# Four column-packed fp32 matmuls split into two pairs around a score tile, in a four-stage attention kernel

## The chip, the cores and the metric

The kernel runs on one core of a Trainium2 chip. The metric is device time in microseconds (us) of one execution, as the median of several runs; lower is better. One execution is also profiled; its trace gives the start and the duration of every instruction of TensorE (PE for its matmuls, PEld for its weight loads), VectorE (DVE), ScalarE (ACT), GpSimd (POOL), of SyncE's queue (SP, which issues most DMAs), and every DMA landing.

## The reference

Sixteen sequences of 512 tokens with 256 features, 16 heads of 16 features, go through four blocks. Each adds to x an attention over the layer-normalised x.

```
x = x + attn_a(layernorm(x))     # causal
x = x + ffn(layernorm(x))        # "split": tokens are in one of two classes, keys of the own class only
x = x + attn_b(layernorm(x))     # rotary, all keys
x = x + ffn(layernorm(x))        # "split" again
# each: softmax(q k^T * scale, masked) v, then an output projection
```

The core of every block is, for each sequence and head, a 512 x 512 matrix of scores, its row maxima, its exponentials, and the product of the exponentials with the values.

## The kernel before, in words

**Stages.** The four blocks are four stages, one after the other: causal, split, rotary, split. A split stage begins with a pass that finds the classes. In a stage the 16 sequences ("batches" B) are worked off in turn, by one `body` per batch, two bodies to a turn of the hardware loop.

**Slots.** A body has 16 slots. The order in each slot is written out by hand for every engine; nothing is scheduled by a planner. Per slot TensorE does, in this order:

- `scores_t` (L1158, bf16): two matmuls of 512 columns into one of two PSUM tiles `scores_t`, the transposed scores of one head and one half of the keys. ScalarE takes the exponential (L974) into `probs`. In the causal stage the matmuls are 512, 384, 256 and 128 columns wide for the key tiles 0 to 3, and one of 128 columns adds the mask.
- `max_tile(0)`, `max_tile(1)` (L1127, bf16): scores for the row maxima of a head that comes six slots later, 512 columns each, into one of two PSUM banks `scores`. VectorE reduces each bank (L704). A tile waits until the tile two before it has been reduced.
- the turns of place 0 (see below), then `scores_t` again, then `max_tile(2)`, and in a split stage in slots 1, 5, 9 and 13 four matmuls for the register tokens (L1141).
- `output_sums` (L1179, fp32): for one group of four heads and one key tile kt, `values` (32 columns a head) is the stationary operand and `probs` streams 512 columns (causal: 512, 384, 256, 128 for kt 0 to 3). Each head's result goes to 32 of the 128 partitions of the PSUM bank `o_ps`. A fp32 matmul is two instructions here, so one `output_sums` is eight. Slots 2 to 5 hold kt 0 to 3 of group 0, and so on; slots 0 and 1 finish the last group of the batch before.
- `max_tile(3)`, then the turns of place 1.

**Turns.** The small work between (list `TURNS`) shares one PSUM bank `turn_ps`: for the next batch the transposes of x ("xt", slot 1), the projections ("qk", in slots 2, 3 and 4; "qk", 3 is place 0 of slot 3) and the values ("v", slots 8 and 9); for the current one the shift rows ("sh": minus the row maxima of a group of heads, "sh", 2 in place 1 of slot 6), the output transposes and the output projection.

**The stacks of the next batch.** `q_stack` and `k_stack` hold q and k as three bf16 parts, one above the other. ScalarE takes the projections out, GpSimd splits k and VectorE splits q (`prepare`, L469 to L473; in VectorE's order q's steps stand in slots 3 to 6), and SyncE issues 12 DMAs of 128 KB for k and then 12 for q (L531). In the last step VectorE makes q's lowest part in slot 6, place 1. The two stacks are double buffered. From slot 10 on, `max_head` returns heads of the next batch, so `max_tile(0)` of slot 10 waits for all 24 DMAs.

**The shift rows.** After the turn "sh", VectorE copies it (L783) and ScalarE issues a small DMA into `q_stack` (L994, after its first exponential of the next slot). `scores_t` of slot 8 needs the one of group 2, issued in slot 7.

In the last batch of a stage there is no next batch, and the slots from 10 on have no `max_tile`.

Of the kernel before, what the change touches and what calls it, by code (L numbers as in the profile page):

```python
# [36 lines left out]
G = 4  # L37
NG = H // G
# [48 lines left out]
def finish_turns(kind):  # L87
    return ([("og", 3)] + ([("xo", 3)] if kind == SPLIT else [])
            + [("ot", 0), ("ot", 1), ("out", 0), ("out", 1)])
# [4 lines left out]
def chunks_of(slot):  # L94
    g, c, pair = slot // G, slot % G // 2, slot % 2
    return [(G * g + 2 * pair + i, c) for i in range(2)]


def values_of(slot):

    n = slot - 2
    return (0, n // T, n % T) if n >= 0 else (-1, NG - 1, T + n)


def turns_of(kind, b, slot, place=None):


    first, second = TURNS.get(slot, ([], []))
    turns = first + second if place is None else (first, second)[place]
    return [t for t in turns if b + t[1] < NB and (t[0] not in ("ex", "xo") or kind == SPLIT)]  # L110


def max_head(b, slot):

    h = slot + AHEAD
    off, h = (0, h) if h < H else (1, h - H)
    return (off, h) if b + off < NB else None


def key_start(kind, kt):  # L120

    return kt * P if kind == CAUSAL else 0


def chunk_offset(kind, kt):

    return (L - key_start(kind, kt - 1)) if kt % 2 else 0
# [92 lines left out]
def steps_of(per_body, first=None, last=None):  # L220

    out = []
    for s, kind in enumerate(STAGES):
        if first:
            out += [(s, 0) + lab for lab in first(kind)]
        for b in range(NB):
            out += [(s, b + off) + lab for off, lab in per_body(kind, b)]
        if last:
            out += [(s, NB - 1) + lab for lab in last(kind)]
    return out  # L230


def hybrid_blocks(nc, x_in, w, consts, out):
    ctx = ExitStack()
    with ctx:
# [6 lines left out]
        def sem(name):  # L242
            return ctx.enter_context(nc.semaphore(name))
# [112 lines left out]
        exp_done = Count(sem("exp_done"), steps_of(*chunks))  # L356
        pv_done = Count(sem("pv_done"), steps_of(*tiles))
# [747 lines left out]
        def _(pe):  # L1105
# [5 lines left out]
            def max_tiles(B, h, tiles, slot_in_group):  # L1111

                kind = STAGES[B.s]
                if h == 0 and 0 in tiles:
                    q_in.wait(pe, B)
                    k_in.wait(pe, B)
                r = score_rows(kind, False)
                q, k = q_stack[B.n % 2], k_stack[B.n % 2]
                for t in tiles:

                    max_done.wait_earlier(pe, B, 2, h, t)
                    if t == 0 and slot_in_group is not None:

                        xmax_exp.wait(pe, *slot_in_group)
                    n = (t + 1) * P if kind == CAUSAL else L
                    bank = sm[sm_full.position(B, h, t) % 2]
                    last = nc.tensor.matmul(bank[:, 0:n], q[0:r, h, t * P:(t + 1) * P], k[0:r, h, 0:n],  # L1127
                                            start=True, stop=kind != CAUSAL)
                    if kind == CAUSAL:
                        last = nc.tensor.matmul(bank[:, t * P:(t + 1) * P], ident_b[:, :], causal_qk[:, :],  # L1130
                                                start=False, stop=True)
                    last.then_inc(sm_full.sem, 1)

            def extra_tile(B, g):

                qx_done.wait(pe, B)
                max_done.wait_earlier(pe, B, 2, "extra", g)
                bank = sm[sm_full.position(B, "extra", g) % 2]
                for i in range(G):
                    h = G * g + i  # L1140
                    last = nc.tensor.matmul(bank[XW * i:XW * (i + 1), :], qx[B.n % 2][0:SHIFT, h, :],  # L1141
                                            k_stack[B.n % 2][0:SHIFT, h, :], start=True, stop=True)
                last.then_inc(sm_full.sem, 1)

            def scores_t(B, h, c, i):

                kind = STAGES[B.s]
                if h % G == 0 and c == 0:
                    shift_in.wait(pe, B, h // G)
                if kind == ROTARY and B.n == 0 and h == 0:  # L1150
                    pe.wait_ge(masks_cleared, 2)
                q, k = q_stack[B.n % 2], k_stack[B.n % 2]

                exp_done.wait_earlier(pe, B, 2, h, c)
                for kt in (2 * c, 2 * c + 1):
                    q0 = key_start(kind, kt)
                    off = chunk_offset(kind, kt)
                    last = nc.tensor.matmul(st[i][:, off:off + L - q0], k[0:ROWS, h, kt * P:(kt + 1) * P],  # L1158
                                            q[0:ROWS, h, q0:L], start=True, stop=kind != CAUSAL)
                    if kind == CAUSAL:  # L1160
                        last = nc.tensor.matmul(st[i][:, off:off + P], ident_b[:, :], causal_kq[:, :],  # L1161
                                                start=False, stop=True)
                last.then_inc(st_full.sem, 1)

            def output_sums(B, g, kt):


                kind = STAGES[B.s]
                exp_done.wait(pe, B, G * g + G - 1, kt // 2)
                if g == 0 and kt == 0:  # L1170

                    turn_free.wait(pe, B, "v", 1)
                if kt == 0 and (g or B.n):

                    o_taken.wait(pe, B + (0 if g else -1), (g - 1) % NG)
                q0, off = key_start(kind, kt), chunk_offset(kind, kt)

                for h in range(G):
                    last = nc.tensor.matmul(o_ps[VW * h:VW * (h + 1), q0:L], values[B.n % 2][:, kt, G * g + h, :],  # L1179
                                            probs[kt // 2][:, h, off:off + L - q0], start=kt == 0, stop=kt == T - 1)  # L1180
                last.then_inc(pv_done.sem, 1)

            def turn(B, k, i):
                kind = STAGES[B.s]
# [63 lines left out]
            def body(B):  # L1248

                kind = STAGES[B.s]  # L1250
                for slot in range(H):
                    m = max_head(B.n, slot)
                    after_extra = (B, slot // G) if kind == SPLIT and slot % G == 2 else None

                    def max_tile(t):
                        if m:
                            max_tiles(B + m[0], m[1], [t], after_extra)

                    def turns(place):
                        for k, off, i in turns_of(kind, B.n, slot, place):  # L1260
                            turn(B + off, k, i)

                    (h0, c), (h1, _) = chunks_of(slot)
                    off, g, kt = values_of(slot)
                    scores_t(B, h0, c, 0)
                    max_tile(0)
                    max_tile(1)
                    turns(0)
                    scores_t(B, h1, c, 1)
                    max_tile(2)  # L1270
                    if kind == SPLIT and slot % G == 1:
                        extra_tile(B, slot // G)
                    if B.n + off >= 0:
                        output_sums(B + off, g, kt)
                    max_tile(3)
                    turns(1)

            def finish(B):
                for kt in (T - 2, T - 1):
                    output_sums(B, NG - 1, kt)  # L1280
                for k, i in finish_turns(STAGES[B.s]):
                    turn(B, k, i)

            n_class = 0
            for s, kind in enumerate(STAGES):
# [4 lines left out]
                if kind == SPLIT:  # L1290
# [24 lines left out]
                    nc.tensor.transpose(turn_b2, rows[:, P:2 * P], ident_b[:, :]).then_inc(c_rt, 1)  # L1315
                    n_class += 1
                run_stage(pe, s, first, body, finish)


# [64 lines left out]
```

## Time and profile before

| | us |
|---|---|
| median of 3 runs | 7547.63 |
| lowest, highest | 7531.68, 7548.84 |
| the profiled execution | 7531.68 |
| its span, first to last instruction | 7529.9 |

The profile page gives busy times of each engine over the span, the chain of work that ended last, and the groups of instructions with their idle time before and what released it. The trace answers for one stretch: a timeline, waits, and busy time by window. The mean granted clock of TensorE in this execution was 0.829 of full speed.

### The profile page before, as it was taken

What the parts mean: (1) busy time and instruction counts of PE and PEld (TensorE: products, weight loads), DVE (VectorE), ACT (ScalarE), POOL (GpSimd) and SP (SyncE); (2) the same over time, 40 slices, a digit from 0 to 9 for tenths busy, and PEclk for the clock granted to TensorE, in tenths of its full rate; (3) what the DMA queues carried; (4) which work ended last, traced back from release to release, by engine and by line L of the source; (5) the groups of instructions that cost most, each with busy time, mean ns of one, the idle gap of its engine ahead of it and who ended that gap; (6) DMA issues with size and microseconds to landing.
All of it is one profiled execution on the core that took longest, in us unless ns stands there. A gap on an engine that the chain in (4) does not pass through costs nothing.

```text
span 7529.9 us, 96865 instructions
## 1 busy us (share of the span) xinstructions
PE 5107.5 (68%) x29700; PEld 2295.1 (30%) x29700; DVE 3829.5 (51%) x7928; ACT 2670.8 (35%) x3522; POOL 1117.0 (15%) x539
## 2 busy tenths in 40 slices
PE   3666666675477777777567666576664477887778
PEld 1333333343233333333222222222233133333333
DVE  3444444444355555555455455454544355655555
ACT  1333233231144444444233333333331244444444
POOL 0111010107201011101011011110118011110000
PEclk7888888887688889889778888787877699889889
DMA  3333333321133232233232322323210322222331
GB/s 55 45 48 46 50 51 46 50 41 43 31 47 52 46 48 45 46 51 49 31 41 35 46 38 41 44 32 45 38 38 31 43 49 45 47 48 50 52 47 38
DMA packets 344304, 333.50 MB, mean 44 GB/s; under 512 B 26292, under 2 KB 343608, under 8 KB 343864
## 3 DMA queue, kind: packets, MB, share of 16 engines
q1 hardware_dynamic: 301368, 292.16, 26.5%
q10 hardware_dynamic: 42496, 35.66, 1.5%
q8 instruction: 254, 4.16, 0.2%
q14 instruction: 186, 1.52, 0.1%
HBM read 90.64 MB, written 33.69 MB: 17 GB/s over the span
## 4 chain that ended last, share of the span: by engine, by line
PE 42%; SPq 22%; DMA 14%; DVE 9%; issue 6%; POOL 4%; ACT 2%; DVEq 0%; ACTq 0%; POOLq 0%
SPq L531 21%; DMA q_stack<-parts 13%; PE o_ps L1179 9%; PE scores L1127 9%; PE scores_t L1158 6%; PE turn_ps L1208 5%; PE turn_ps L1237 3%; DVE neg_max L704 3%; PE scores_t L1307 2%; PE turn_ps L1228 1%; PE turn_ps L1232 1%; PE turn_ps L1203 1%; PE turn_ps L1224 1%; DVE xn L680 1%; DVE bn L664 1%
## 5 line engine op out<-in xcount | busy, mean ns | idle before, releaser
L704 DVE TENSOR_REDUCE neg_max<-scores 128x1 f32<-128x512 f32 (+3 forms) x4096 | 2506.1, 635 | 2847.1 <-PE scores L1127 1986.3
L974 ACT ACTIVATE probs<-scores_t 128x1024 f32<-128x1024 f32 (+2 forms) x2048 | 1916.7, 947 | 2617.7 <-PE scores_t L1158 1867.9
L1127 PE MATMUL scores<-k_stack,q_stack 98*128 98x512 bf16 (+4 forms) x4096 | 1528.2, 403 | 1243.5 <-DMA q_stack<-parts 897.9
L1158 PE MATMUL scores_t<-q_stack,k_stack 100*128 100x512 bf16 (+3 forms) x4096 | 1296.2, 392 | 693.8 <-DMA q_stack<-shift_rows 640.4
L1127 PEld LDWEIGHTS scores<-k_stack,q_stack 96*128 96x128 bf16 (+1 forms) x4096 | 414.2, 101 | 2726.8 <-DVE neg_max L704 1316.9
L1179 PE MATMUL o_ps<-probs,values 128*32 128x512 f32 (+1 forms) x8192 | 1112.8, 619 | 0.6 <-ACT probs L974 0.6
L595 POOL TENSOR_SCALAR var_eps<-mean_var 128x4 f32<-128x4 f32 x64 | 14.6, 229 | 4753.9 <-DVE mean_var L671 4672.4
L1158 PEld LDWEIGHTS scores_t<-q_stack,k_stack 100*128 100x128 bf16 x4096 | 391.8, 103 | 1023.2 <-issue 831.6
L1034 ACT COPY att_t<-turn_ps 128x512 f32<-128x512 f32 x128 | 74.9, 585 | 790.4 <-PE turn_ps L1232 790.4
L641 POOL TENSOR_TENSOR att<-att_t,minus_half 128x64 f32 (+1 forms) x32 | 337.6, 10552 | 75.8 <-DVE att_t L906 75.8
L1179 PEld LDWEIGHTS o_ps<-probs,values 128*32 128x32 f32 x8192 | 180.6, 113 | 340.9 <-issue 276.0
L1130 PE MATMUL scores<-causal_qk,ident_b 128*128 128x128 bf16 x1024 | 238.3, 238 | 0.0
L469 POOL TENSOR_TENSOR parts<-qk_f,parts 128x1024 bf16<-128x1024 f32 x60 | 127.6, 2127 | 711.0 <-ACT parts L1018 489.6
L1161 PE MATMUL scores_t<-causal_kq,ident_b 128*128 128x128 bf16 x1024 | 211.8, 232 | 0.0
L1018 ACT ACTIVATE qk_f<-turn_ps 128x512 f32<-128x512 f32 x192 | 114.6, 597 | 270.9 <-PE turn_ps L1208 270.9
L1307 PE MATMUL scores_t<-wq_class,xn_t 128*128 128x256 f32 x512 | 177.0, 519 | 35.4 <-ACT xn_t L1092 35.4
L1298 PE MATMUL scores_t<-ident,xn 128*128 128x128 f32 x256 | 62.8, 426 | 192.8 <-DVE xn L889 180.3
L981 ACT COPY out_sums<-o_ps 128x512 f32<-128x512 f32 x256 | 149.1, 583 | 117.2 <-PE o_ps L1179 117.1
L1203 PE MATMUL turn_ps<-ident,xn 128*128 128x128 f32 x512 | 94.0, 313 | 125.4 <-DVE xn L680 122.2
L793 DVE TENSOR_TENSOR x_res<-turn_ps,x_res 128x512 f32<-128x512 f32 x128 | 88.5, 691 | 160.3 <-PE turn_ps L1237 160.3
L1228 PE MATMUL turn_ps<-values,x_probs_both 128*8 128x32 f32 x4096 | 163.9, 204 | 6.4 <-DVE att L738 4.5
L1228 PEld LDWEIGHTS turn_ps<-values,x_probs_both 128*8 128x8 f32 x4096 | 146.2, 97 | 64.3 <-issue 26.8
(133 smaller groups left out, 5370.8 us busy)
## 6 DMA issues: line engine op xcount, KB each, us to landing
k_stack<-parts SPq DMA_DIRECT2D x768, 128.0 KB
q_stack<-parts SPq DMA_DIRECT2D x768, 128.0 KB
x_new<-x_after SPq DMA_DIRECT2D x80, 512.0 KB, 11.1
x_after<-x_res ACTq DMA_DIRECT2D x48, 512.0 KB, 2.9
x_res<-x_after SPq DMA_DIRECT2D x48, 512.0 KB, 4.2
x_new<-x SPq DMA_DIRECT2D x16, 512.0 KB, 17.8
x_res<-x SPq DMA_DIRECT2D x16, 512.0 KB, 3.9
out<-x_res ACTq DMA_DIRECT2D x16, 512.0 KB, 2.9
```

What stands on the lines that cost most here:

```text
L531: sp.dma_start(tile[B.n % 2][row:row + 8, :, :], parts[:, first_tile + j, part, :]).then_inc(here, 16)
L641: nc.gpsimd.tensor_tensor(inv_norms[:, here], norms[:, here], minus_half[:, :], ALU.pow).then_inc(c_inv, 1)
L704: nc.vector.tensor_reduce(neg_max[:, h % G, t:t + 1], bank[:, 0:n], AX.X, ALU.max, negate=True).then_inc(max_done.sem, 1)
L974: nc.scalar.activation(probs[c][:, h % G, 0:n], st[i][:, 0:n], ACT.Exp).then_inc(exp_done.sem, 1)
L1127: last = nc.tensor.matmul(bank[:, 0:n], q[0:r, h, t * P:(t + 1) * P], k[0:r, h, 0:n], start=True, stop=kind != CAUSAL)
L1130: last = nc.tensor.matmul(bank[:, t * P:(t + 1) * P], ident_b[:, :], causal_qk[:, :], start=False, stop=True)
L1158: last = nc.tensor.matmul(st[i][:, off:off + L - q0], k[0:ROWS, h, kt * P:(kt + 1) * P], q[0:ROWS, h, q0:L], start=True, stop=kind != CAUSAL)
L1179: last = nc.tensor.matmul(o_ps[VW * h:VW * (h + 1), q0:L], values[B.n % 2][:, kt, G * g + h, :], probs[kt // 2][:, h, off:off + L - q0], s ...
L1208: last = nc.tensor.matmul(turn_ps[:, :], weight[:, kt, m * P:(m + 1) * P], xn_t[:, kt, :], start=kt == 0, stop=kt == KT - 1)
L1228: last = nc.tensor.matmul(turn_heads[0:8, h, :], x_probs_t[:, kt, XW * h:XW * h + 8], values[B.n % 2][:, kt, G * i + h, :], start=kt == 0, ...
L1237: last = nc.tensor.matmul(turn_ps[:, j * D:(j + 1) * D], att_t[:, kt, t * P:(t + 1) * P], wo[kind][:, kt, :], start=kt == 0, stop=kt == KT ...
L1307: last = nc.tensor.matmul(st[0][:, D * t:D * (t + 1)], xn_t[:, kt, t * P:(t + 1) * P], wq_class[:, kt, :], start=kt == 0, stop=kt == KT - 1)
```

## The change

`output_sums` gets an argument `half`. Half 0 does the first two heads of the group and keeps the three waits; half 1 does the other two and carries the one semaphore increment. In a slot `max_tile(3)` now stands between the halves: before the change the order was sums of four heads, tile 3; now it is sums of two heads, tile 3, sums of the other two heads. In `finish` the two halves follow each other directly. No matmul is added or removed, and nothing changes on the other engines.

```
-            def output_sums(B, g, kt):
+            def output_sums(B, g, kt, half):
                 kind = STAGES[B.s]
-                exp_done.wait(pe, B, G * g + G - 1, kt // 2)
-                if g == 0 and kt == 0:
+                if half == 0:
+                    exp_done.wait(pe, B, G * g + G - 1, kt // 2)
+                if g == 0 and kt == 0 and half == 0:
                     turn_free.wait(pe, B, "v", 1)
-                if kt == 0 and (g or B.n):
+                if kt == 0 and half == 0 and (g or B.n):
                     o_taken.wait(pe, B + (0 if g else -1), (g - 1) % NG)
                 q0, off = key_start(kind, kt), chunk_offset(kind, kt)
-                for h in range(G):
+                for h in (2 * half, 2 * half + 1):
                     last = nc.tensor.matmul(o_ps[VW * h:VW * (h + 1), q0:L], ...)
-                last.then_inc(pv_done.sem, 1)
+                if half:
+                    last.then_inc(pv_done.sem, 1)
...
                     if B.n + off >= 0:
-                        output_sums(B + off, g, kt)
+                        output_sums(B + off, g, kt, 0)
                     max_tile(3)
+                    if B.n + off >= 0:
+                        output_sums(B + off, g, kt, 1)
                     turns(1)
...
             def finish(B):
                 for kt in (T - 2, T - 1):
-                    output_sums(B, NG - 1, kt)
+                    for half in range(2):
+                        output_sums(B, NG - 1, kt, half)
```

## Rows read from the trace of the kernel before

**Rows 1.** The page: engines' busy time, the chain's shares, the group of L1179.

```profile
PE 5107.5 (68%) x29700; PEld 2295.1 (30%) x29700; DVE 3829.5 (51%) x7928; ACT 2670.8 (35%) x3522; POOL 1117.0 (15%) x539
...
PE 42%; SPq 22%; DMA 14%; DVE 9%; issue 6%; POOL 4%; ACT 2%; DVEq 0%; ACTq 0%; POOLq 0%
...
L1179 PE MATMUL o_ps<-probs,values 128*32 128x512 f32 (+1 forms) x8192 | 1112.8, 619 | 0.6 <-ACT probs L974 0.6
```

**Rows 2.** Waits, whole span: waiter, releaser, total us, times, longest.

```profile
PE scores L1127 <- DMA q_stack<-parts: 897.9, 64, 52.3
PE scores_t L1158 <- DMA q_stack<-shift_rows: 640.4, 66, 11.9
PE scores L1127 <- DVE neg_max L704: 297.5, 317, 5.8
...
DVE neg_max L704 <- PE scores L1127: 1986.3, 1091, 46.5
```

**Rows 3.** L1179 alone in stretches of 0.1 us; (x) counts matmuls in flight.

```profile
2627.30:2627.40 0.10, 0.10 (x4) 0.09 (x8) 1.00 0.16 36
...
2627.70:2627.80 0.10, 0.10 (x8) 0.00 (x0) 1.00 0.00 0
```

**Rows 4.** Timeline of TensorE, split stage: start us, duration us, instructions.

```profile
2626.93 0.38 PE L1127 MATMUL scores<-k_stack,q_stack 98*128 98x512 bf16 x1
2627.24 1.06 PE L1179 MATMUL o_ps<-probs,values 128*32 128x512 f32 x8
2628.23 0.39 PE L1127 MATMUL scores<-k_stack,q_stack 98*128 98x512 bf16 x1
2628.46 0.60 PE L1232 MATMUL turn_ps<-ident,att 128*128 128x128 f32 x4
```

**Rows 5.** Timeline, causal stage: an `output_sums` of 384 columns and tile 3.

```profile
1004.23 0.85 PE L1179 MATMUL o_ps<-probs,values 128*32 128x384 f32 x8
...
1005.02 0.39 PE L1127 MATMUL scores<-k_stack,q_stack 96*128 96x512 bf16 x1
```

**Rows 6.** Timeline of TensorE, one split batch: slots 3, 8 and 10.

```profile
2566.49 1.88 PE L1208 MATMUL turn_ps<-xn_t,wk_split 128*128 128x512 f32 x4
...
2601.80 1.03 PE L1158 MATMUL scores_t<-q_stack,k_stack 100*128 100x512 bf16 x2 [10.30 <-DMA q_stack<-shift_rows]
...
2620.40 0.77 PE L1127 MATMUL scores<-k_stack,q_stack 98*128 98x512 bf16 x2 [4.60 <-DMA q_stack<-parts]
...
2623.23 1.48 PE L1179 MATMUL o_ps<-probs,values 128*32 128x512 f32 x8
2624.65 0.39 PE L1127 MATMUL scores<-k_stack,q_stack 98*128 98x512 bf16 x1
```

**Rows 7.** Timelines of GpSimd, SyncE's and ScalarE's queues: split, last row causal.

```profile
2569.67 2.13 POOL L469 TENSOR_TENSOR parts<-qk_f,parts 128x1024 bf16<-128x1024 f32 x1 [17.89 <-ACT parts L1018]
...
2576.50 9.75 SPq L531 DMA_DIRECT2D k_stack<-parts  x12
...
2589.23 20.77 SPq L531 DMA_DIRECT2D q_stack<-parts  x12
...
2588.03 0.62 ACTq L994 DMA_DIRECT2D q_stack<-shift_rows  x1
...
1059.07 24.99 SPq L531 DMA_DIRECT2D q_stack<-parts  x12
```

**Rows 8.** Waits of TensorE from slot 10 to slot 3: split, then rotary.

```profile
PE scores L1127 <- DVE neg_max L704: 1.6, 1, 1.6
PE turn_ps L1203 <- DVE xn L680: 1.0, 1, 1.0
...
PE scores L1127 <- DVE neg_max L704: 5.4, 1, 5.4
```

**Rows 9.** Waits on the stacks by stage: split 2100 to 3600, causal, rotary.

```profile
PE scores L1127 <- DMA q_stack<-parts: 105.9, 15, 10.8
...
PE scores L1127 <- DMA q_stack<-parts: 256.3, 15, 20.0
...
PE scores L1127 <- DMA q_stack<-parts: 245.7, 14, 20.6
```

**Rows 10.** Busy by window behind the wait of slot 8: PE, PEld, DVE, ACT, POOL, clock.

```profile
2601.80:2606.00 4.20, 4.20 (x38) 2.42 (x39) 1.69 (x5) 1.02 (x1) 0.00 (x0) 0.50 0.57 83
```

## The prediction

> **What bounds the kernel now.** I read the page first: TensorE is busy for 68% of the span, and the chain that ended last runs 42% through it and 36% through SyncE's queue and DMAs [rows 1]. Then the waits: TensorE stands still 898 us for the stacks of the next batch and 640 us for shift rows, ten or more us at a time, and only 298 us for VectorE's reductions [rows 2]. VectorE in turn waits 1986 us for score tiles [rows 2]; that is the wait which an earlier tile 3 could shorten, but VectorE is 51% busy and is fed by a TensorE that is never waiting for it long.
>
> Then one batch in order of time. "qk", 3 (slot 3) starts at 2566.49 [rows 6]; ScalarE's copy of it releases GpSimd at 2569.67, and k's first DMA is issued at 2576.50, q's first at 2589.23 [rows 7]. TensorE meanwhile reaches slot 8, waits 10.3 us for shift rows, reaches slot 10 and waits 4.6 us for q's stack, until 2620.40 [rows 6]. So a batch is a ring of two parts. From "qk", 3 to slot 10 the DMAs set the time, and TensorE has slack. From slot 10 through slots 15, 0, 1, 2 to "qk", 3 of the next body TensorE itself sets it.
>
> **What a half costs.** During an `output_sums` four matmuls are in flight, then eight for a moment while the second pass of each head takes over from the first, then four again [rows 3]. The four heads stream side by side, each into its own 32 columns; the eight instructions take two passes, not eight. From 2627.24 to tile 3 at 2628.23 are 0.99 us [rows 4]; eight one after the other would be four times that. A half of two heads still has two passes of 512 columns. It leaves half the array idle and takes as long as the whole did. Half 0 therefore delays tile 3 as much as before, and half 1 is added time.
>
> The price of one: the step from a score tile to the sums is 0.31 (2626.93 to 2627.24), the sums 0.99, while tile 3 to the next full-width matmul is 0.23 [rows 4]. With half 1 behind tile 3 the slot grows by 0.31 + 0.99 - 0.23 = 1.07 us. Where the clock is low the passes double: behind the wait of slot 10 the sums took 1.42 [rows 6].
>
> The causal stage has narrower sums. The one of 384 columns took 1005.02 - 1004.23 = 0.79 us [rows 5]. With 0.99 for 512 that is 0.20 per 128 columns and 0.19 fixed; the step in (0.31 against 0.23) makes the fixed part of an added half 0.27.
>
> The Trainium skill, TensorEngine Tiling (Array Packing), Key Properties, says that a change of tiling mode drains TensorE, and this change doubles such crossings. The trace agrees in kind: 0.31 against 0.23 on the way in. Without any drain the price would be the two passes alone, 4 x 0.20 = 0.80 us, and the sum below, over its 570 uncovered halves, about 150 us smaller; by the row it is 1.07 [rows 4].
>
> **Where it lies.** 16 `output_sums` in a body, but not all count.
>
> Slots 3 to 9 (seven of them) lie beside the DMAs. k's DMAs start from "qk", 3 through GpSimd alone. q's are issued 12.7 us after k's in the split stage, and this moment does move: VectorE's last step stands in slot 6, behind three or four added halves, so 3 to 4 us later. I cost this at nothing, since the queue is backed up: the 12 DMAs of q took SyncE 24.99 us where they followed k's at once (causal) and 20.77 us where they began later (split) [rows 7]; what is late at the start is caught up by the end. The shift rows of slot 7 were issued at 2588.03 and let slot 8 go at 2601.80, 13.8 us later [rows 7, 6], queued behind k's data; issued 4 us later they meet less in front of them. So slot 8 starts at about the same time or up to 4 us later, and slot 10's wait takes the difference. The cover: 105.9/15 = 7.1 us a batch in slot 10 in the split stage, 17 in the causal and 17.5 in the rotary one [rows 9], besides slot 8's ten. The added work there is 7 x 1.07 = 7.5 us, of which slots 3 to 7 come out of slot 8's wait first. If that cover were gone, the bound is 7.5 us more a batch.
>
> Slots 10 to 15 and 0 to 2 (nine) lie on TensorE's path: 9 x 1.07 = 9.6 us. Off this goes what TensorE waits there anyway behind a half 1. In slot 0 it waits 1.6 us for VectorE, in slot 1 1.0 us for the normalised x [rows 8]; VectorE starts what these wait for after tile 3, which comes no later than before, so each wait gives up to 1.07. I take 2.2 with small ones. Net 7.4 us a split batch. In the rotary stage slot 0 waits 5.4 us [rows 8], and may leave the clock low; I add 0.8 for halves at low clock: 8.2. Causal: slots 10 to 15 and 0 to 2 stream 3072 columns, 24 x 0.20 + 9 x 0.27 = 7.2, plus 0.5 for low clock behind slot 10's 17 us, less 2.2: 5.5.
>
> The sum, with 15 passages from batch to batch in a stage. The last batch has no DMAs to hide seven halves and slot 2 of the first comes on top, 8 in all; its slots from 10 on have no tile between the halves and cost nothing.
>
> - causal: 15 x 5.5 + 6 = 88 (the seven last halves are 16 x 0.20 + 7 x 0.27 = 5, slot 2 one more)
> - split, twice: 15 x 7.4 + 8 x 1.07 = 120, so 240
> - rotary: 15 x 8.2 + 8.6 = 132
>
> Together 460 us, on 7531.7 of the profiled execution: 7992. That execution is 16 us under the median, so I say 8000. The pass for the classes has no such code.
>
> From below: halves of 0.80 with no fixed part, 5.0 x 45 + 2.6 x 15 + 23 = 287, so 7820. From above: nothing hidden. All 1112.8 us of the group [rows 1] come once more: 8640. I stand near the first since the row of the DMA queue speaks for cover, and the place of the waits for no more than that.
>
> **The rivals.**
>
> *The stacks come late too.* If q's DMAs or the shift rows land as much later as VectorE and ScalarE let them go, 3 to 4 us of every batch more are on the path: 60 x 3.8 = 230, so 8230. For it: slot 8 went 13.8 us after ScalarE's issue [rows 6, 7], which may be a fixed lag. Against: 24.99 against 20.77. Slot 10 would tell.
>
> *More is swallowed.* Shorter waits in slots 8 and 10 may leave the clock up. Behind slot 8's wait it stood at 0.50 for 4.2 us [rows 10], some 2 us lost each time; saving one such stretch in most of the 30 split batches and a larger part of the slot edges gives 100 to 150 less: 7870.
>
> *It all disappears in the DMA waits.* They are 1538 us in all [rows 2], more than the 1113 that could be added. Then 7548, no change. Against: the waits stand in slots 8 and 10, and nine of 16 halves come behind them; in a split batch TensorE has no wait above 1.6 us there [rows 8].
>
> *Faster.* If the cost of a group went with its instructions, a half would be 0.5 us, TensorE's total would stay, and tile 3 would come 0.5 us sooner. The 317 waits on reductions [rows 2] could give 0.5 each, 160 us: 7390. This decides if a pair takes under about 0.6 us, since the crossings cost 0.1 to 0.2 a slot. Against: four in flight, in two passes [rows 3].
>
> **How the numbers follow.** The likeliest (0.60) is 8000, by itself 7900 to 8110. Late stacks 0.16, more swallowed 0.15, no change 0.04, faster 0.04, something above 8300 0.01. Within 0.3% (23 us), about what a measurement can tell here, is no change. Slower holds 0.92. The range 7830 to 8240 leaves out the two cases below and the far top, about 1 in 10 with the edges 2 in 10.
>
> **What would show it.** In the profile after: L1179 still 8192 instructions, but its busy time near 2100 instead of 1113, and two matmuls in flight; tile 3 about 1 us behind the start of half 0; TensorE near 80% of the span and its waits on `parts` and on the shift rows down by some 300 to 450 us in sum, still long in the causal and rotary stages; from k's first issue to slot 10's release the same 44 us in a split batch (2576.50 to 2620.40). DVE's wait for scores grows. I am wrong if a pair of heads is much under 0.9 us, if slot 10's release moves against k's first DMA, or if the waits on the DMAs stay as they were.

## The result, and the profile after

| | us |
|---|---|
| before, median | 7548.24 |
| changed kernel, median of 4 runs (lowest, highest) | 7896.6 (7883.01, 7908.3) |
| ratio, 95% interval | 1.0471 (1.045 to 1.0491) |
| the profiled execution after | 7908.3, span 7905.5 |

The change costs 348 us where 452 were forecast. The page of the changed kernel, the same parts as [rows 1]:

```profile
PE 5907.6 (75%) x29700; PEld 2365.2 (30%) x29700; DVE 3865.0 (49%) x7928; ACT 2673.6 (34%) x3522; POOL 1110.4 (14%) x539
...
PE 52%; SPq 16%; DMA 13%; DVE 10%; issue 5%; ACT 2%; DVEq 0%; POOL 0%; ACTq 0%; POOLq 0%
...
L1180 PE MATMUL o_ps<-probs,values 128*32 128x512 f32 (+1 forms) x8192 | 2077.3, 595 | 0.6 <-ACT probs L974 0.6
```

The same 8192 instructions are busy 2077.3 us instead of 1112.8, and TensorE has a larger part of the chain, SyncE's queue a smaller one. With [rows 1] this gives an account of the two profiled executions:

| TensorE | before | after | difference |
|---|---|---|---|
| sums (L1179, now L1180) busy | 1112.8 | 2077.3 | +964.5 |
| busy outside the sums | 3994.7 | 3830.3 | -164.4 |
| idle | 2422.4 | 1997.9 | -424.5 |
| span | 7529.9 | 7905.5 | +375.6 |

So 965 us were added, of which 164 and 425 do not show in the span. The 164 are no shorter matmuls. In the traces all matmuls but the sums, taken by themselves, are busy for 4148 us before and 4160 after; what grew is the time in which they overlap with sums, from 153 to 330 us, since there are twice as many pieces, each with an end that overlaps the next matmul, and since the shift transposes now lie inside a half (below). The score matmuls themselves took a little less, here the tiles of L1127 before and after:

```profile
L1127 PE MATMUL scores<-k_stack,q_stack 98*128 98x512 bf16 (+4 forms) x4096 | 1528.2, 403 | 1243.5 <-DMA q_stack<-parts 897.9
...
L1127 PE MATMUL scores<-k_stack,q_stack 98*128 98x512 bf16 (+4 forms) x4096 | 1451.7, 391 | 903.1 <-DMA q_stack<-parts 675.0
```

Who gave the idle time back, in the waits of the whole span, against [rows 2]:

```profile
PE scores L1127 <- DMA q_stack<-parts: 675.0, 63, 54.3
PE scores_t L1158 <- DMA q_stack<-shift_rows: 612.7, 66, 11.4
PE scores L1127 <- DVE neg_max L704: 200.3, 227, 4.7
...
PE turn_ps L1205 <- DVE xn L680: 88.3, 43, 33.5
```

The last of these, the wait for the normalised x, was before:

```profile
PE turn_ps L1203 <- DVE xn L680: 122.2, 64, 33.5
```

The stacks gave 223 us, the reductions 97, the normalised x 34, the shift rows only 28.

In stretches of 0.1 us inside a half, the sums alone, as in [rows 3], there are two matmuls in flight, and four while one pass takes over from the other:

```profile
3044.50:3044.60 0.10, 0.10 (x2) 0.00 (x0) 1.00 0.00 0
...
3045.60:3045.70 0.10, 0.10 (x4) 0.00 (x0) 1.00 0.00 0
```

The timeline of TensorE in slots 10 and 11 of a split batch, which answers to [rows 4]:

```profile
3040.39 0.39 PE L1127 MATMUL scores<-k_stack,q_stack 98*128 98x512 bf16 x1
3040.70 0.62 PE L1180 MATMUL o_ps<-probs,values 128*32 128x512 f32 x2
3040.72 0.23 PE L1219 MATMUL turn_ps<-ident_b,shift_parts 128*32 128x128 bf16 x1
3041.16 0.60 PE L1180 MATMUL o_ps<-probs,values 128*32 128x512 f32 x2
3041.69 0.60 PE L1158 MATMUL scores_t<-q_stack,k_stack 100*128 100x512 bf16 x2
...
3043.75 1.05 PE L1180 MATMUL o_ps<-probs,values 128*32 128x512 f32 x4
3044.73 0.39 PE L1127 MATMUL scores<-k_stack,q_stack 98*128 98x512 bf16 x1
3045.05 1.05 PE L1180 MATMUL o_ps<-probs,values 128*32 128x512 f32 x4
3046.03 0.66 PE L1234 MATMUL turn_ps<-ident,att 128*128 128x128 f32 x4
```

Half 0 takes 0.98 us to tile 3 (3043.75 to 3044.73), what the whole took (0.99); tile 3 to half 1 is 0.32 and half 1 itself 0.98. In slot 10 the shift transpose, 32 columns wide as well, starts 0.02 us after half 1 and ends within it: it costs no time of its own any more (0.99 us from half 1 to the next full-width matmul with it, 0.98 without).

One ring of the changed kernel in a split batch, SyncE's queue, ScalarE's queue and TensorE, as in [rows 6, 7]:

```profile
2995.21 8.69 SPq L531 DMA_DIRECT2D k_stack<-parts  x12
...
3010.66 15.58 SPq L531 DMA_DIRECT2D q_stack<-parts  x12
```

```profile
3009.70 0.63 ACTq L994 DMA_DIRECT2D q_stack<-shift_rows  x1
```

```profile
3020.94 1.03 PE L1158 MATMUL scores_t<-q_stack,k_stack 100*128 100x512 bf16 x2 [7.05 <-DMA q_stack<-shift_rows]
...
3037.78 0.60 PE L1127 MATMUL scores<-k_stack,q_stack 98*128 98x512 bf16 x2 [1.23 <-DMA q_stack<-parts]
```

q's DMAs start 15.5 us behind k's instead of 12.7, and their 12 issues take 15.58 us instead of 20.77: here the late start is more than caught up. Slot 10 goes 42.6 us after k's first DMA (before: 43.9). This one batch flatters the change. Over the 15 batches of the first split stage q's issues take 20.1 us instead of 22.8 on the mean, about the 2.8 by which they start later; in the second split stage it is 18.7 instead of 19.9. And while the shift DMA lets slot 8 go 11.2 us after its issue here, against 13.8 in the batch of [rows 6, 7], the mean from issue to slot 8 hardly moved: by stage 14.0, 14.1, 14.4 and 12.8 us before, 14.2, 14.0, 14.5 and 13.3 after, though the issue came 3.0 us later after k's first DMA in the split stages.

The same split over all batches, from the traces: the mean over the batches of each stage from k's first DMA to the first tile of slot 10 (beside the DMAs), and from there to k's first DMA of the next batch (TensorE's own), in us.

| stage | beside the DMAs, before, after | TensorE's own, before, after | added, forecast for it |
|---|---|---|---|
| causal | 50.8, 51.3 | 49.8, 53.5 | 3.7, 5.5 |
| split | 46.7, 47.0 | 55.8, 61.6 | 5.9, 7.4 |
| rotary | 52.2, 53.2 | 65.3, 71.0 | 5.7, 8.2 |
| split | 44.3, 45.7 | 56.3, 60.8 | 4.5, 7.4 |

### The profile page after: what moved, and what is told of

It is laid out like the page before. It is cut to its first block, busy times and chain, and to the rows that moved or that the text cites. A ratio compares the mean times of both kernels' runs of the same rounds, so it can differ in the third digit from the quotient of the medians.

```text
span 7905.5 us, 96865 instructions
## 1 busy us (share of the span) xinstructions
PE 5907.6 (75%) x29700; PEld 2365.2 (30%) x29700; DVE 3865.0 (49%) x7928; ACT 2673.6 (34%) x3522; POOL 1110.4 (14%) x539
## 4 chain that ended last, share of the span: by engine, by line
PE 52%; SPq 16%; DMA 13%; DVE 10%; issue 5%; ACT 2%; DVEq 0%; POOL 0%; ACTq 0%; POOLq 0%
PE o_ps L1180 17%; SPq L531 16%; DMA q_stack<-parts 13%; PE scores L1127 9%; PE scores_t L1158 7%; PE turn_ps L1210 6%; PE turn_ps L1239 3%; DVE neg_max L704 3%; PE scores_t L1312 2%; PE turn_ps L1230 1%; PE turn_ps L1226 1%; PE turn_ps L1234 1%; DVE bn L664 1%; PE turn_ps L1205 1%; DVE parts L473 1%
## 5 line engine op out<-in xcount | busy, mean ns | idle before, releaser
L1127 PE MATMUL scores<-k_stack,q_stack 98*128 98x512 bf16 (+4 forms) x4096 | 1451.7, 391 | 903.1 <-DMA q_stack<-parts 675.0
L1180 PE MATMUL o_ps<-probs,values 128*32 128x512 f32 (+1 forms) x8192 | 2077.3, 595 | 0.6 <-ACT probs L974 0.6
L1158 PE MATMUL scores_t<-q_stack,k_stack 100*128 100x512 bf16 (+3 forms) x4096 | 1258.1, 382 | 652.3 <-DMA q_stack<-shift_rows 612.7
L1127 PEld LDWEIGHTS scores<-k_stack,q_stack 96*128 96x128 bf16 (+1 forms) x4096 | 410.5, 101 | 2242.0 <-DVE neg_max L704 1059.2
L1158 PEld LDWEIGHTS scores_t<-q_stack,k_stack 100*128 100x128 bf16 x4096 | 374.2, 101 | 1318.0 <-issue 1108.9
L1180 PEld LDWEIGHTS o_ps<-probs,values 128*32 128x32 f32 x8192 | 310.4, 111 | 574.8 <-issue 511.3
L1226 PE MATMUL turn_ps<-ident,out_sums 128*128 128x128 f32 x1024 | 161.3, 280 | 7.8 <-DVE x_res L793 4.9
## 6 DMA issues: line engine op xcount, KB each, us to landing
x_new<-x_after SPq DMA_DIRECT2D x80, 512.0 KB, 11.2
```

Source lines behind the costliest of these rows:

```text
L1226: last = nc.tensor.transpose(turn_ps[:, t * P:(t + 1) * P], out_sums[:, t * P:(t + 1) * P], ident[:, :])
```

## The experiments

All times are medians; "before" is the kernel before on the same chip as each group of runs.

**Which slots pay.** Two kernels in which the halves stand apart in some slots only.

```
-                    max_tile(3)
+                    apart = 3 <= slot <= 9          # the other kernel: not 3 <= slot <= 9
+                    if B.n + off >= 0 and not apart:
+                        output_sums(B + off, g, kt, 1)
+                    max_tile(3)
+                    if B.n + off >= 0 and apart:
+                        output_sums(B + off, g, kt, 1)
```

> The halves stand apart only in slots 3 to 9; in the other slots the group is whole. Theory A (a half costs 1.07 us, but beside the stack DMAs it is free) expects no loss but that of the last batches, some 4 x 7 us: 7575. Theory B, A with a gain through the clock (the wait of slot 10 shrinks in the split stages, so the clock stays up behind it, about 1.5 us in each of 30 split batches), expects about 7530. The rival, that the 349 us spread evenly over all halves, expects 7/16 of them: 7700.

> The halves stand apart only in slots 10 to 15 and 0 to 2. Theory A expects the whole loss of the change less the last batches: about 7870. Theory B expects more than the whole change shows, since slot 10's wait stays long and its clock low: about 7910. The rival of an even spread expects 9/16 of 349: 7745.

Measured: halves in slots 3 to 9, 7564.93 against 7545.46, ratio 1.0019 (0.9998 to 1.0039). Halves in slots 10 to 2, 7887.78, ratio 1.043 (1.038 to 1.0479). The even spread is out: seven of 16 halves cost about 19 us, nine cost 342. Theory A, with 7575 and 7870, is the nearer one; B, with 7530 and 7910, is out in the first kernel, and the second lies between the two. Slots 3 to 9 of the four last batches, which have no cover, are 2.8, 6.7, 6.6 and 6.8 us longer in the profiled execution, 23 us: that is the whole 19, and the same slots of the other 60 batches cost nothing measurable. The wait for the stacks was 661.5 us with halves in 3 to 9, and with halves in 10 to 2 it stayed:

```profile
PE scores L1127 <- DMA q_stack<-parts: 920.5, 64, 53.2
```

**Is it the piece or its heads?** The group split unevenly.

```
-                for h in (2 * half, 2 * half + 1):
+                for h in ((0,), (1, 2, 3))[half]:
```

> The group is split into one head and three instead of two and two. If each piece costs its two passes however many heads it has, the time is that of the change, 7897 within 20. If a piece costs by its heads, the piece ahead of tile 3 would be shorter (0.5 us instead of 1), the other longer, and VectorE would be fed sooner; some 30 to 100 us less than the change.

Measured 7878.94, ratio 1.0431 (1.0382 to 1.0479), 18 us under the changed kernel, as expected within 20; the intervals of the two ratios overlap. A slot of it in the timeline:

```profile
3033.18 1.04 PE L1180 MATMUL o_ps<-probs,values 128*32 128x512 f32 x2
3034.16 0.39 PE L1127 MATMUL scores<-k_stack,q_stack 98*128 98x512 bf16 x1
3034.48 1.06 PE L1180 MATMUL o_ps<-probs,values 128*32 128x512 f32 x6
3035.47 0.66 PE L1234 MATMUL turn_ps<-ident,att 128*128 128x128 f32 x4
```

The piece of one head takes 0.98 us to the next matmul, the piece of three 0.99. The Trainium skill, TensorE: Matmul & The Clock Gate, Part 3, puts the span of packed matmuls at one matmul and some ns for each further tile; by that rule a pair costs what four cost, and the traces agree: 0.98 us for one head or two, 0.99 for three or four.

**The cover taken away.** Of each 12 stack DMAs ten are left out in the batches inside the hardware loop, in the kernel before and in the changed one, so the scores are no longer those of the reference.

```
                     for i, part in enumerate(blocks):
                         row = DH * i + 8 * j
+                        if B.turn is not None and i:
+                            sp.sem_inc(here, 16)
+                            continue
                         sp.dma_start(...)
```

> The kernel before with the cover taken away: in the batches inside the hardware loop only the highest part's two DMAs of 12 are issued for each of k and q, so the other rows of the stacks stay from an earlier batch (the output is then not the reference's). The waits for the stacks in slots 10 and most of the shift-row waits should go: 900 to 1400 us less than before, 6200 to 6600.

> The changed kernel with the same 20 of 24 stack DMAs left out. Theory: with no cover every half shows, 48 full-width batches x 16 x 1.07 plus the causal ones, 1019 us gross, less 60 batches x 2 to 3 us of waits that halves fill: 800 to 900 us over the kernel before with light stacks. The rival, that a half costs about 0.35 us wherever it stands, expects 350 us over it.

Measured: 6043.08 (ratio to before 0.8009, 0.7996 to 0.8023), 1503 us less than before and so below the 6200 to 6600 expected, and 6685.6 (0.8861, 0.884 to 0.8882). The difference is 643 us, nearly twice that of the change with its cover, and not the 350 of the rival; but also not the 800 to 900 expected. The waits of the two, the light kernel before first, then the light changed one:

```profile
PE scores L1130 <- DVE neg_max L707: 301.5, 331, 6.0
PE scores L1130 <- DMA q_stack<-parts: 229.1, 8, 54.2
...
PE scores_t L1161 <- DMA q_stack<-shift_rows: 54.2, 10, 11.7
```

```profile
PE scores L1130 <- DMA q_stack<-parts: 214.6, 8, 53.5
PE scores L1130 <- DVE neg_max L707: 202.7, 236, 4.6
...
PE scores_t L1161 <- DMA q_stack<-shift_rows: 54.4, 10, 11.2
```

The waits for shift rows fell from 640 us to 54 with the stack DMAs gone, and the mean from the issue of slot 7 to slot 8 from 14 us to 4, so it was the stacks' data that held them back. Their busy times:

```profile
PE 4861.4 (80%) x29700; PEld 2203.8 (36%) x29700; DVE 3821.6 (63%) x7928; ACT 2663.0 (44%) x3522; POOL 1117.1 (18%) x539
...
L1182 PE MATMUL o_ps<-probs,values 128*32 128x512 f32 (+1 forms) x8192 | 1066.6, 595 | 0.6 <-ACT probs L977 0.6
```

```profile
PE 5692.8 (85%) x29700; PEld 2303.8 (34%) x29700; DVE 3853.0 (58%) x7928; ACT 2662.2 (40%) x3522; POOL 1109.4 (17%) x539
...
L1183 PE MATMUL o_ps<-probs,values 128*32 128x512 f32 (+1 forms) x8192 | 2010.2, 578 | 0.6 <-ACT probs L977 0.6
```

The sums rose by 944 us, the busy time outside them fell by 112 (overlap again: all other matmuls by themselves are 3948 us before and 4016 after) and idle time by 197, in spans of 6044.1 and 6678.8. With few DMA waits in the way this pair also shows each slot's price: mean length from the first `scores_t` of one slot to that of the next in us, first split stage, 14 batches.

| slot | 10 | 11 | 12 | 13 | 14 | 15 | 0 | 1 | 2 |
|---|---|---|---|---|---|---|---|---|---|
| light before | 3.62 | 3.77 | 5.70 | 5.38 | 3.67 | 5.91 | 4.97 | 5.73 | 5.29 |
| light after | 4.43 | 4.84 | 6.86 | 6.55 | 4.47 | 6.36 | 5.02 | 5.42 | 5.69 |
| added | 0.81 | 1.07 | 1.16 | 1.17 | 0.81 | 0.45 | 0.05 | -0.31 | 0.41 |

Slots 11, 12 and 13 pay the 1.07 of the forecast or a little more. Slots 10, 14 and 2 have a shift transpose, which now rides beside half 1. The slots around the edge between two bodies pay almost nothing: nine halves cost 5.6 us, not 7.4.

**The edge alone.** `apart = slot in (15, 0, 1, 2)`.

> The halves stand apart only in slots 15, 0, 1 and 2, around the edge between two bodies. The prediction had them at 4 x 1.07 - 2.2 = 2.1 us a full-width batch net, in all about 120 us: 7665. The new theory, that the waits of TensorE there (loop edge, reductions, normalised x) and the shift transpose take in nearly all, expects 0.4 to 0.8 us a batch: 7570 to 7595. If so, the loss of the change is made in slots 10 to 14.

Measured 7635.39 against 7542.02, ratio 1.0115 (1.0091 to 1.0139), 93 us. This lies between the two expectations, so the new theory is wrong too. In this kernel the four slots grew by 1.0 (causal), 1.4, 1.5 and 1.4 us a batch, against 0.6 in the light pair of the first split stage. For full width the forecast's 2.1 was too much by 0.6 to 0.7; the causal stage's 1.0 is what the same working gives there (10 x 0.20 + 4 x 0.27 - 2.2 = 0.9). It is not the longer slots 10 to 14 that let the edge swallow nearly all: with halves in 10 to 2 the four slots grew by 1.0, 1.4, 1.2 and 1.0 us, and in the changed kernel by 0.8, 1.8, 1.2 and 1.0. Only with the light stacks is it less (0.3, 0.6, 0.4 and 0.8). Why is open.

**Tile 3 first, nothing split.** From the kernel before:

```
+                    max_tile(3)
                     if B.n + off >= 0:
                         output_sums(B + off, g, kt)
-                    max_tile(3)
```

> From the kernel before: tile 3 stands ahead of the whole group, so VectorE gets it 1 us sooner and nothing is split. Theory: no half is paid, the transposes of the shift rows run beside the group's 32-column streams (0.25 us in 3 uncovered slots of each batch) and the waits for VectorE behind slots 15 and 0 shrink by up to 1 us each: 7400 to 7480. The rival: tile 3 now waits for the bank of tile 1, up to 0.6 us in slots with no turn in between: 7550 to 7700.

Measured 7449.03, ratio 0.9848 (0.9802 to 0.9894), within the 7400 to 7480 expected. Slot by slot against before, the gain was in slots 14, 0, 1, 2 and 6, the loss in slots 5, 9, 11, 12 and 13 (up to 0.9 us) and in the rotary stage's slot 4 (1.3). Two kernels put tile 3 first in five slots only (`if slot in (...)`).

> From the kernel before: tile 3 ahead of the whole group in slots 14, 0, 1, 2 and 6 alone, which were shorter with tile 3 first everywhere, and behind the group in the others, of which slots 5, 9, 11, 12 and 13 had grown by up to 0.9 us. Expected: 7400 to 7440, below both kernels and below tile 3 first everywhere (7449). If the gains at the edge only came from what the other slots gave up, it is no better than 7449.

> As tile 3 first in five slots, but in slots 14, 15, 0, 1 and 2; slot 15 was missing there. Theory: what an early tile 3 gains shows in the slot behind it (slot 0 was 0.7 to 1.4 us longer without it in slot 15), since VectorE's statistics and the loop edge begin that much sooner; slots 11 to 13 keep the old order and do not grow. Expected 7380 to 7440, faster than tile 3 first everywhere (7449). The rival, that the gain of tile 3 first everywhere is made in the slots left out here, expects 7500 or more.

With (14, 0, 1, 2, 6): 7509.98, ratio 0.9946 (0.9927 to 0.9965), worse than with all, and not the 7400 to 7440 expected. Slot 0 was 0.7 to 1.4 us longer than with all: what slot 15 gains shows in slot 0, what slot 5 gains in slot 6. With (14, 15, 0, 1, 2): 7442.74 against 7552.28, ratio 0.9848 (0.9819 to 0.9876). The edge slots carry the whole gain, and the rival's 7500 is out; but it is not faster than tile 3 first everywhere, as was expected, since the spreads of the two overlap. These two are the fastest kernels here that compute the reference, some 1.5% under the kernel before. Waits with tile 3 first in these five slots, against [rows 2]:

```profile
PE scores L1127 <- DVE neg_max L704: 275.1, 364, 5.9
...
PE turn_ps L1203 <- DVE xn L680: 89.9, 41, 33.5
```

These two waits give 22 and, from 122.2 before, 32 us of the 110 in the medians. The remainder is not in one wait; part of it may be the shift transposes of slots 14 and 2, now straight behind the sums (slots 14 and 2 are 0.1 to 0.7 us shorter in the table's way of counting).

## Why the prediction was right, and where its sizes were off

- **A half costs what the whole did.** Shown: two in flight instead of four, 0.98 us each, busy time of the sums up by 965, forecast "near 2100" and measured 2077; and one head costs like three.
- **The sum.** 460 us were forecast over the profiled execution, and the two profiled spans differ by 376. TensorE's own part was forecast at 5.5 + 7.4 + 8.2 + 7.4 = 28.5 us for a batch of each stage and grew by 19.8, which over 15 passages is 131 us too much. The part beside the DMAs was put at nothing and grew by 3.3, 49 us too little. The last batches and ends take the remaining 30, forecast 32. So two errors of opposite sign stand in the total, and that 8000 came within 103 us is in part luck. The medians differ by 348, as the profiled execution was 16 us under the median before and 12 over it after.
- **Slots 3 to 9 are free beside the DMAs.** Shown by the kernel with halves there alone: 19 us, and those are the last batches, forecast at 5 + 3 x 7.5 = 27.5. In the changed kernel the part beside the DMAs is 0.3 to 1.4 us a batch longer; with halves in 10 to 2, where q's DMAs start no later, it is so by 0.1 to 1.2, so the late start of q's DMAs is not shown to be the cause.
- **q's late start is caught up, and slot 10's release keeps its distance from k's first DMA.** Shown for the first split stage: issues 2.7 us shorter for a start 2.8 us later, 47.0 us for 46.7. In the second, 1.2 of 2.8 are caught up and slot 10 goes 1.4 us later. The late-stacks rival, at 3.8 us a batch, is out at its size.
- **Shift rows issued later "meet less in front of them".** This step failed. From issue to slot 8 are 12.8 to 14.4 us on the mean of a stage before and 13.3 to 14.5 after, the fixed lag that the late-stacks rival had named, and slot 8 goes 2.1 to 3.5 us later after k's first DMA. It did no harm: slot 10's wait took it in, as the prediction allowed for with "or up to 4 us later".
- **The mis-sized term is the net price of the nine halves on TensorE's path.** 7.4 us for a split batch measured 5.9 and 4.5, 8.2 for the rotary one 5.7, 5.5 for the causal one 3.7. The shift transposes of slots 10 and 14, which I had not seen would go in beside a half, give 0.26 each (0.81 for 1.07). The edge, where 2.1 net measured 1.4 to 1.5, gives 0.6 to 0.7 (slot 2's transpose is in this). In the rotary stage I had added 0.8 and in the causal one 0.5 for low clock, which no run shows. In the causal stage slots 10 to 14 of the light pair grew by 3.4 us, where 14 x 0.20 + 5 x 0.27 gives 4.2; 0.5 of the 0.8 are the two transposes again, the rest is slot 11 (0.61 for 0.87). That leaves 6.2 for the split and 6.3 for the rotary stage, and with halves in 10 to 2, where slot 10's wait is as long as before, TensorE's own part did grow by 6.3, 6.3 and 6.1 us.
- **More is swallowed** (7870) was a rival; 7897 stands between it and the likeliest case, just under the latter's own range. Its mechanism, the clock, is there but small. The mean granted clock rose from 0.829 to 0.867, and the 8192 matmuls of the two score lines took 403 ns (L1127) and 392 ns (L1158) before and 391 and 382 after, some 90 us together. But in the light pair, where the waits for the stacks hardly changed, they fell by some 57 us too (383 to 375, 373 to 367), and the clock rose from 0.903 to 0.927. What shorter waits in slot 10 gave beyond that is the difference between the kernel with halves in 10 to 2 and the changed one: own parts of 3.9, 6.3, 6.3 and 6.1 us against 3.7, 5.9, 5.7 and 4.5, some 43 us in 15 passages by single executions; the medians (342 and 19 apart, 348 together) leave 13. The rival had 100 to 150.
- **The waits on the stacks and shift rows** were to fall by 300 to 450 us and fell by 251. The halves in slots 3 to 9 add less as well: 2.9, 5.8, 5.5 and 5.8 us a batch in the light pair instead of 7.5 at full width (slots 6 and 7 of a split batch only 0.2 and 0.3), 301 us in 15 passages. Less the 49 by which the part beside the DMAs grew, that is 252. TensorE is busy for 75% of the span, where near 80% was forecast.
- **Faster** failed as argued, by the two passes. What it was after, VectorE's tile sooner, is worth something where the group stays whole: 1.3 to 1.5% in the two best runs with tile 3 first.

## What to carry to other kernels

The matmuls packed side by side into 32 columns cost by the piece here, not by the head: before you put anything between them, count the pieces, and move the other work to one end of the group. Price an addition by where it stands in the ring: the same half cost next to nothing beside the DMAs, 0.8 to 1.2 us at full width in slots 10 to 14, and less around the edge. Take waits as means over all batches: the one batch shown here had a shorter lag behind the shift DMA, and the mean had not. A busy time got by taking one group's off the engine's is not that of the others, for they overlap. Where a prediction subtracts waits, look also for small work that can run beside the new instruction, and at the edge of the loop body, where here four halves cost 1.4 to 1.5 us instead of 2.1.

## What the runs showed of the hardware

A 32-column transpose of 128 columns started 0.02 us behind two fp32 matmuls of other 32-column strips and cost nothing beside them (0.99 us to the next full-width matmul, 0.98 without it). A small DMA behind a backlog of large ones took 14.1 and 12.8 us on the mean of the two split stages to release its reader when it was issued 11.5 us after the first of them, and 14.0 and 13.3 us when it was issued 14.5 us after; with ten of twelve of the large ones gone it took some 4 us, and the waits for it fell from 640 to 54 us.
